# A graph layer on one core: row loads addressed by byte offsets, both row-fetched tiles in one pair, and other first and last stages

## The diff under test

1. The host hands the row numbers of both row-fetched tiles over in one array. In the first stage they are loaded, multiplied by 1,024 on VectorE and stored to HBM as byte offsets. A row load takes its address from such an offset in a byte view of the table. SyncE reads 32 offsets at a time into registers, ScalarE 16.
2. The two row-fetched tiles of a block, so far one in the second and one in the last group of eight pairs, are now one pair of the second group, multiplied by one instruction. GpSimd leaves out two tiles there and gathers one more in the last group: 60 in a block, as before.
3. `aggT` is zeroed by VectorE and ScalarE alone; ScalarE reads a zero column.
4. The last pair of output tiles goes through the loop's form of projection and store during the last edge tiles. The last four gathers have a semaphore each, and the last two tiles are multiplied and summed one by one. The last projection is of one tile and reads `aggT` itself. The bias of the output is added in PSUM just ahead of `x`, two VectorE operations in a row.

```diff
+        table_bytes = node_table.bitcast(U8).rearrange("n d -> (n d)")
+        row_at = nc.dram_tensor("row_at", (NBLK + 2, 2 * P), I32, kind="Internal").ap()
...
+        def row_in_table(byte):
+            return table_bytes[bass.ds(byte, ROW)].rearrange("(a n) -> a n", a=1)
...
+                if v == 11:
+                    sp.dma_start(row_calc, src_rows).then_inc(rows_listed, 16)
...
+                if v == 21:
+                    sp.wait_ge(rows_scaled, 1)
+                    sp.dma_start(row_at, row_calc).then_inc(row_at_stored, 16)
...
             def fetch_rows(z, first, rows=16):
-                for p in range(first, first + rows, 8):
-                    _, at = nc.values_load_multi_w_load_instructions(
-                        hand_idx[0:1, z, p:p + 8], engines=[nc.sync.engine], min_val=0, max_val=N - 1,
-                        skip_runtime_bounds_check_because="src holds row numbers of x")
-                    for k in range(8):
-                        sp.dma_start(hand[p + k:p + k + 1, z, :], node_table[bass.ds(at[k], 1), :]
-                                     ).then_inc(hand_landed[z], 16)
+                for n in range(first, first + rows):
+                    if n % SPLOAD == 0:
+                        held[0] = nc.values_load_multi_w_load_instructions(
+                            sp_idx[0:1, z, n:n + SPLOAD], engines=[nc.sync.engine], min_val=0, max_val=(N - 1) * ROW,
+                            skip_runtime_bounds_check_because="src holds row numbers of x")[1]
+                    sp.dma_start(row_pair[z][n:n + 1, 0, :].bitcast(U8), row_in_table(held[0][n % SPLOAD])
+                                 ).then_inc(sp_landed[z], 16)
...
-            pool.memset(agg_flat[:, 0:ZP], 0.0).then_inc(agg_zero, 1)
...
-            def gather_block(b, by_act):
+            def gather_block(b):
                 for c in range(4):
                     pool.wait_ge(idx_staged, 4 * b + c + 1)
-                    gather(b, c, 0, 7 if c == 1 and by_act else 8)
-                    gather(b, c, 1, 8 if c < 3 else 6 if isinstance(b, int) and b == 0 else 5)
+                    gather(b, c, 0, 6 if c == 1 and not (isinstance(b, int) and b == 0) else 8)
+                    gather(b, c, 1, 6 if c == 3 else 8)
...
             gather(NBLK, 0, 0)
-            gather(NBLK, 0, 1, 4)
+            pool.wait_ge(msg_ready, 32 * NBLK - 2)
+            pool.sem_inc(gather_turn, 1)
+            for t in range(4):
+                pool.indirect_dma_start(out=gathered[:, 1, t, :], out_offset=None, in_=node_table,
+                                        in_offset=bass.IndirectOffsetOnAxis(ap=src_stage[:, 0, 8 + t:9 + t], axis=0)
+                                        ).then_inc(tail_landed[t], 16)
...
+            copy_aT(NBLK)
             for j in range(2):
                 seed(IT - 1, j)
+            store_out(NBLK)
...
-            act.wait_ge(last_go, 1)
-            nc.scalar.copy(aT_sb[:].rearrange("p h t n -> p h (t n)"),
-                           aggT[:, :, EARLY * PER:(EARLY + 1) * PER]).then_inc(last_aT, 1)
...
-            nc.vector.memset(agg_flat[:, ZP:ZD], 0.0).then_inc(agg_zero, 1)
+            nc.vector.memset(zero_col[:], 0.0).then_inc(zero_set, 1)
+            nc.vector.memset(agg_flat[:, 0:ZD], 0.0).then_inc(agg_zero, 1)
...
+                if v == 17:
+                    dve.wait_ge(rows_listed, 16)
+                    nc.vector.tensor_scalar(row_calc, row_calc, float(ROW), None, ALU.mult).then_inc(rows_scaled, 1)
...
+                if (c, u, r) == (1, 1, 1) and turn:
+                    z, turns = turn
+                    dve.wait_ge(sp_landed[z], 16 * P * turns)
+                    dve.wait_ge(act_landed[z], 16 * P * turns)
+                    rows = row_pair[z]
...
+            def add_x(total, ready):
+                sums = ps_B[:].rearrange("p (t d) -> p t d", t=2)
+                nc.vector.tensor_tensor(sums, sums, bias2[:, 2, :, :], ALU.add).then_inc(out_biased, 1)
+                dve.wait_ge(out_biased, total)
+                nc.vector.tensor_tensor(out_sb[:], sums, x_res, ALU.add).then_inc(ready, 1)
...
+            def last_half(t):
+                dve.wait_ge(tail_landed[t], 16)
+                nc.vector.tensor_tensor(msg[:, 1, t % 2, :], ps_E[1][:, t % 2, :], gathered[:, 1, t, :], ALU.mult
+                                        ).then_inc(tail_msg, 1)
...
+                if j == 2:
+                    pe.wait_ge(aT_ready, NBLK - 1)
+                    out_product(ps_B, lambda h, t: aT_sb[:, h, t, :]).then_inc(out_mm, 1)
+            for t in range(2):
+                pe.wait_ge(tail_msg, t + 1)
+                for h in range(H):
+                    last = nc.tensor.matmul(ps_A[0][:, h, 0:WIN], msg[:, 1, t, h * P:(h + 1) * P], sel[:, 0, 2 + t, :],
+                                            start=False, stop=(t == 1), skip_group_check=True)
+            last.then_inc(seg_done, 1)
...
-            pe.wait_ge(last_aT, 1)
-            out_product(ps_B, lambda h, t: aT_sb[:, h, t, :]).then_inc(last_mm, 1)
-            pe.wait_ge(last_tile_aT, 1)
-            out_product(ps_E[0][:].rearrange("p t d -> p (t d)"), lambda h, t: hT_sb[:, 0, h, :], tiles=1
-                        ).then_inc(last_mm, 1)
+            pe.wait_ge(last_go, 1)
+            out_product(ps_E[0][:].rearrange("p t d -> p (t d)"),
+                        lambda h, t: aggT[:, h, (NT - 1) * P:NT * P], tiles=1).then_inc(last_mm, 1)
```

More of the change, by code:

```diff
@@ L5, with gnn_program @@
 QUAD = 4 * TE
-def gnn_program(nc, x, src, src_raw, src_hand, src_act, dst, base, edge, w_node, b_node, w_edge, b_edge, w_out, b_out, out):
+def gnn_program(nc, x, src, src_raw, src_rows, dst, base, edge, w_node, b_node, w_edge, b_edge, w_out, b_out, out):
     import concourse.bass as bass
@@ L39, in gnn_program @@
     NCUT = 256
-    ZP, ZD, ZA = 2048, 5120, 2048
+    ROW = 4 * D
+    SPLOAD, ACTLOAD = 32, 16
+    ZD, ZA, ZB = 4096, 2048, 2560
     assert GE == TPG * TE and D == 2 * P and NT == 2 * NPAIR + 1 and NQ == 13
     assert IT == 4 * NBLK + 1 and KQ == 4 * (IT - 1) + 3 and G == 2 * IT and NTILE == 16 * IT
-    assert EARLY == NPAIR - 1 and AW >= N + WIN and ZD + 4 * ZA == H * AW and ZA <= ZD
+    assert EARLY == NPAIR - 1 and AW >= N + WIN and ZD + 2 * ZA + 2 * ZB == H * AW
     assert src.shape[1] == 64 * (NBLK + 1) and src_raw.shape[1] == RAW
@@ L186, in gnn_program @@
         raw_landed = sem("raw_landed")
-        hand_idx_loaded = [sem(f"hand_idx_loaded{z}") for z in range(2)]
+        zero_set = sem("zero_set")
+        tail_landed = [sem(f"tail_landed{t}") for t in range(4)]
+        tail_msg = sem("tail_msg")
+        rows_listed = sem("rows_listed")
+        rows_scaled = sem("rows_scaled")
+        row_at_stored = sem("row_at_stored")
+        sp_idx_loaded = [sem(f"sp_idx_loaded{z}") for z in range(2)]
+        sp_landed = [sem(f"sp_landed{z}") for z in range(2)]
         act_idx_loaded = [sem(f"act_idx_loaded{z}") for z in range(2)]
@@ L190, in gnn_program @@
         act_idx_seen = sem("act_idx_seen")
-        hand_landed = [sem(f"hand_landed{z}") for z in range(2)]
         raw_stats = sem("raw_stats")
@@ L309, in edge_block @@
                             fetch_rows(1 - z, 32 * c + 16 * s)
-            load_hand_indices(1, 1)
-            load_hand_indices(2, 0)
+            sp.wait_ge(row_at_stored, 16)
+            load_sp_indices(1, 1)
+            load_sp_indices(2, 0)
             for z in range(4):
@@ L321, in _ @@
             load_edges(IT - 1, 1)
+            sp.wait_ge(out_ready, NBLK - 1)
+            sp.dma_start(x_res, rows_of(x, 2 * EARLY, 2)).then_inc(x_res_loaded, 16)
             sp.wait_ge(flag_ready, 1)
@@ L419, in _, with zero_sums @@
             nc.scalar.activation(eps_root[:], eps_col[:], ACT.Sqrt)
+            def zero_sums(at, n):
+                nc.scalar.copy(agg_flat[:, at:at + n], zero_col[:].to_broadcast([P, n])).then_inc(agg_zero, 1)
+            act.wait_ge(zero_set, 1)
+            zero_sums(ZD, ZA)
+            zero_sums(ZD + ZA, ZA)
             deviation(0)
@@ L457, in copy_aT @@
             def copy_aT(b):
-                act.wait_ge(flushed, 16 * b + 4)
+                act.wait_ge(flushed, 16 * b + (1 if isinstance(b, int) and b == NBLK else 4))
                 act.wait_ge(out_mm, b - 1)
@@ L467, in load_act_indices, with fetch_rows @@
             def load_act_indices(b, z):
-                act.dma_start(act_idx[:, z, :], src_act[bass.ds(b, 1), :]).then_inc(act_idx_loaded[z], 16)
+                act.dma_start(act_idx[:, z, :], row_at[bass.ds(b, 1), P:2 * P]).then_inc(act_idx_loaded[z], 16)
             held = [None]
-            def fetch_rows(z, first, rows):
+            def fetch_rows(z, first, rows=4):
                 for n in range(first, first + rows):
-                    if n % 8 == 0:
+                    if n % ACTLOAD == 0:
                         held[0] = nc.values_load_multi_w_load_instructions(
```

(108 more changed lines are left out.)

51 lines of the change are left out of this document (24 added, 27 removed).

## The program it belongs to

```python
h = jnp.maximum(_layernorm(x, axis=-1), 0.0)
node_t = h @ W_node + b_node
edge_t = edge_attr_128 @ W_edge + b_edge
messages = node_t[src] * edge_t
aggregated = jax.ops.segment_sum(messages, dst, num_segments=6250)
x = x + aggregated @ W_out + b_out
```

## Where the time went without the edit

| what | us |
|---|---|
| time, median of three (2010.94 to 2013.69) | 2013.31 |
| the profiled execution's own time | 2010.38 |
| its span | 2008.6 |
| GpSimd: 1,514 indirect gathers of node rows, busy, 0.95 each | 1437.8 |
| GpSimd: idle time ahead of these gathers | 486.2 |
| TensorE matmul busy | 1727.0 |
| TensorE waiting for edge features, 73 times | 163.2 |
| VectorE busy | 931.4 |
| ScalarE busy, without the issuing of DMAs | 583.2 |
| last output projection of two tiles, start to end | 3.38 |

### Its profile

How to read it: one execution, slowest core, us unless ns; L and a number is a source line. 1 busy time by engine, 2 the same in 40 slices (tenths; PEclk the granted TensorE clock), 3 DMA queues, 4 the chain that set the end, 5 groups by cost and what they waited for, 6 DMA issues and landing times.

```text
span 2008.6 us, 55198 instructions
## 1 busy us (share of the span) xinstructions
PE 1727.0 (86%) x10471; PEld 1572.1 (78%) x10471; DVE 931.4 (46%) x2155; ACT 583.2 (29%) x1027; POOL 1488.7 (74%) x1574
## 2 busy tenths in 40 slices
PE   8789898898898888898888898898888888888997
PEld 6678787787787888787887887787887787877886
DVE  6354444444444444444444454444444444544543
ACT  6522232222222232232232222222222222222231
POOL 7677777777777777777777777777777777777774
PEclk9899899998998998898998999998998998999998
DMA  9755555555555555555555555555555555555553
GB/s 301 250 156 172 156 172 172 173 169 171 172 160 182 173 157 174 172 170 173 173 166 173 168 175 172 167 175 173 167 171 172 163 167 170 164 173 173 165 186 115
DMA packets 138045, 349.09 MB, mean 174 GB/s; under 512 B 36196, under 2 KB 56960, under 8 KB 137728
## 3 DMA queue, kind: packets, MB, share of 16 engines
q0 software_dynamic: 75072, 205.10, 34.9%
q1 hardware_dynamic: 50206, 132.09, 19.8%
q10 hardware_dynamic: 12450, 9.20, 1.5%
HBM read 333.42 MB, written 12.82 MB: 172 GB/s over the span
## 4 chain that ended last, share of the span: by engine, by line
SPq 25%; PE 22%; issue 18%; ACTq 14%; DMA 8%; POOL 5%; DVE 3%; ACT 3%; DVEq 1%; POOLq 0%
SPq L291 17%; ACTq L478 12%; PE ps_E L899 10%; PE ps_A L913 10%; SPq L287 5%; POOL gathered L366 5%; DMA e_sb<-in_edge 4%; ACT ps_E L438 3%; DMA gathered<-node_table,src_stage 2%; DVE msg L690 2%; SPq L279 2%; DMA x_ring<-in_x 1%; ACTq L475 1%; PE ps_B L940 1%; PE ps_E L873 1%
## 5 line engine op out<-in xcount | busy, mean ns | idle before, releaser
L366 POOL DMA_INDIRECT gathered<-node_table,src_stage x1514 | 1437.8, 950 | 486.2 <-issue 413.7
L899 PE MATMUL ps_E<-we_sb,e_sb 128*128 128x256 f32 x3224 | 933.1, 415 | 175.1 <-DMA e_sb<-in_edge 163.2
L913 PEld LDWEIGHTS ps_A<-sel,msg 128*128 128x128 f32 x6448 | 905.9, 204 | 153.1 <-DVE msg L690 63.3
L913 PE MATMUL ps_A<-sel,msg 128*128 128x80 f32 x6448 | 877.9, 282 | 88.2 <-DVE msg L690 88.0
L438 ACT COPY ps_E<-bias 128x512 f32<-128x512 f32 x802 | 472.4, 589 | 1242.4 <-issue 629.6
L899 PEld LDWEIGHTS ps_E<-we_sb,e_sb 128*128 128x128 f32 x3224 | 593.8, 204 | 244.4 <-issue 112.4
L690 DVE TENSOR_TENSOR msg<-ps_E,gathered 128x512 f32<-128x512 f32 x733 | 500.9, 683 | 236.5 <-DMA gathered<-node_table,src_stage 120.0
L699 DVE TENSOR_TENSOR aggT<-aggT,ps_A 128x160 f32 x403 | 129.6, 322 | 604.9 <-PE ps_A L913 581.8
L650 DVE TENSOR_TENSOR sel<-ps_I,rel 128x320 f32<-128x320 f32 x403 | 193.9, 481 | 42.2 <-issue 37.9
L703 DVE COPY src_stage<-src_all 128x16 int32 (+1 forms) x100 | 18.7, 187 | 153.7 <-ACT aT_sb L460 153.7
L353 POOL DMA_INDIRECT raw<-in_x,src_early x50 | 47.4, 949 | 15.1 <-issue 15.1
(11 more groups left out here) (72 smaller groups left out, 289.2 us busy)
## 6 DMA issues: line engine op xcount, KB each, us to landing
e_sb<-in_edge SPq DMA_DIRECT2D x202, 512.0 KB
hand<-node_table SPq DMA_DIRECT2D x3072, 1.0 KB
act_hand<-node_table ACTq DMA_DIRECT2D x1536, 1.0 KB
x_ring<-node_table ACTq DMA_DIRECT2D x1536, 1.0 KB
gathered<-node_table,src_stage POOLq DMA_INDIRECT x1514
x_ring<-in_x SPq DMA_DIRECT2D x12, 512.0 KB, 6.6
node_table<-msg SPq DMA_DIRECT2D x24, 256.0 KB, 5.3
x_ring<-in_x SPq DMA_DIRECT2D x23, 256.0 KB
```

The costliest lines, as they stand in the source:

```text
L366: pool.indirect_dma_start(out=gathered[:, s, j, :], out_offset=None, in_=node_table, in_offset=bass.IndirectOffsetOnAxis(ap=src_stage[:, c ...
L899: last = nc.tensor.matmul(ps_E[j % 4][0:TE, t, :], e_sb[:, (j // 4) % 2, c * TE:(c + 1) * TE], we_sb[:], start=False, stop=True, skip_grou ...
L913: last = nc.tensor.matmul(ps_A[u % 2][:, h, 0:WIN], msg[0:TE, j % 4, t, h * P:(h + 1) * P], sel[0:TE, u % 2, 2 * r + t, :], start=(r == 0 ...
```

## Measured

Faster: a run takes 1.2% less time than it did.

The changed kernel takes 1986.39 us (median of four, 1984.57 to 1989.86), the kernel before 2012.12 us (median of four, 2007.85 to 2013.69). The ratio is 0.9877, 95% interval 0.9856 to 0.9899: 1.2% faster, some 26 us.

The account below looks back on a forecast made before the run. GpSimd was taken to bound the loop, with a gather every 1.25 us. The loop's 8 us and the end's 6 us sum to 14 us: 2013.3 falls to 1999.5 us, range 1992 to 2007.

Parts of the forecast that it names:

- the gathers' shadow: In the loop: the other 155 us that TensorE waited for edge features were said to be hidden behind GpSimd's gathers.
- SyncE's 71 us in a block: SyncE's eight groups fill some 71 of a block's 75 us; cheaper row loads should cut that by a quarter or more.
- the loop's term: Stalls between gathers in the loop: 8 us of about 16 counted as won, most of it where the loop starts.
- the 16 us: In the loop: what GpSimd's 63.9 us of waits for VectorE's messages hold beyond 0.30 us each, about 16 us.
- the waits under issue: GpSimd's 413.7 us of idle time under issue: about 11 us lie beyond 0.30 us each.
- The rival: Paired tile and two output additions stall gathers 0.8 us in each of 24 blocks: about 2019 us; slower given chance 0.07.
- The end: After the last gather: one tile's sum saves about 2 us, no `aggT` copy and one projected tile about 4 more.
- The start: The first stage, ahead of the loop, was said to stay as it is.

## Afterwards

### Why the prediction was right in direction and too small in size

**The main cause.** As far as the runs show it, the cheaper addressing of the row loads made the gain: it gave SyncE and ScalarE slack, and GpSimd's gathers, which set the pace at 1.25 us each, were no longer held up. SyncE's waiting for TensorE, its spare time, rose from 73.2 to 469.6 us, and the steps between gathers that were too long fell from 22.2 us to none in blocks 1 to 24. With the addressing alone undone on both engines, and the pair, the earlier wait and the new ends kept, the kernel took 2014.3 us, as long as before (ratio 1.001, 0.9987 to 1.0033), where the changed kernel takes 1986.4, and 23.6 us of such steps were back. How much of those 27.9 us is the price of the addressing itself stays open, because ScalarE's pause at each turn of its loop was 1.7 to 2.0 us longer in that run than in the others (5.2 us in the mean, for 3.1 to 3.5), and the stalls lie only in the blocks that those turns begin.

**What was right.** The forecast said that GpSimd bounds the loop although the chain of waits shows SyncE, that 1,514 gathers stay, and that only the stalls between them can be won. The trace after confirms it: the mean step is 1.253 us, and the chain now shows GpSimd first, at 32% of the span, with SyncE at 1%. TensorE's wait for edges fell by 161 us, from 163.2 to 2.1, while the loop gained 21.3: most of that wait did lie in the gathers' shadow. The row loads became cheaper by nearly what was forecast, a quarter or more of SyncE's 71 us in a block: 16 of them took 5.1 us in place of 7.65, and with the register loads some 15 us of the 71 were saved, a fifth.

**The step that failed** is the size of the loop's term: "I count 8 us of the 16 as won, most of it where the loop starts". The loop won 21.3 us, and nearly all of it in blocks 1 to 24, where 22.2 us of too long steps went to none; the first block gave 1.0 us. Two things were misjudged. (A small slip beside it: 14 us less than 2013.3 is 1999.3 us and not 1999.5.)

First, half of the 16 us was left standing, as if the change did not touch it. All of the stalls of blocks 1 to 24 are gone in the changed kernel. The wait that shows ScalarE's part stood in the list of waits, VectorE's 153.7 us for the copy of the finished sums, 23 times; only SyncE's was priced. With ScalarE's old addressing alone that wait returned in full (156.0 us), with SyncE's alone not at all (65.6 us).

Second, the waits under issue were left out without a reason. Ten of them in the loop, 4.0 us beyond 0.305 us each and up to 2.1 us long, were not fixed cost; they vanished with the 15.4 us of long waits for VectorE's messages.

**How the two engines combine.** With SyncE's old addressing alone the kernel took 1986.7 us, with ScalarE's alone 1990.9 us, with both 2014.3 us. Together they cost far more than their sum. Two readings fit, and no run separates them. By the first, the gather buffer and VectorE's lead absorb one late engine and not two: VectorE's waiting for gathers, a measure of its lead, was 562.8, 255.9 and 213.9 us in the three. By the second, it is ScalarE's pause at its loop's turn: 5.2 us in the mean of ten with both undone, 3.1 with ScalarE's alone, some 20 us in all, where the too long steps of blocks 1 to 24 differ by 18.0 (23.6 and 5.7). No run changed the depth of the buffer or the length of the loop's body, and why the pause grew is open. Half of the change is enough: byte offsets read 8 at a time took 1989.6 us, row numbers read 32 and 16 at a time 1989.7, both with hardly a stall in blocks 1 to 24.

**The rival.** The pairing was feared for a wait on both engines' rows at once and for two output additions in a row, about 2019 us. No such stall is in the trace after. Whether the pairing or the earlier wait helped is only half answered. With SyncE waiting again for the last messages of each block the changed kernel took 1985.9 us, so with the new addressing the earlier wait is worth nothing. With the old addressing, pair and earlier wait brought the time no lower than before; yet the 8.6 us of stalls at the second group's first gather were gone there, and longer ones at the third group, with the longer pauses, stood in their place. The pairing alone was never undone.

**The end** was forecast at 6 us and gave 3.2. From last product to last flush 2.1 us were saved, about as forecast, from flush to store 2.8 of about 4. There the clock was left out: the four matmuls of the one-tile projection took 2.07 us at a granted clock of 0.50, after two idle stretches of 1.3 us each, where they had taken 1.03 at 1.00. Left out too was that the work moved into the tail, a projection of two tiles and two output additions of 0.69 us, stands on TensorE and VectorE when the last rows land. The last product began 5.6 us after the last gather in place of 3.4, and that took 2.2 us back. The last 0.5 us came behind the last store.

**The start** stayed as forecast: the first gather began at 71.94 us in place of 72.06.

### What to carry to other kernels

When one engine sets the pace, list its stalls by place in the loop, not only by the releaser's name, and ask of every engine that feeds it how much slack it has in one round. Costs of two such engines need not add: here the old addressing cost 0.3 and 4.5 us on one engine alone and 27.9 on both. Before an experiment's loss is put down to its edit, look in its trace for what else changed; here it was a pause that the edit does not name. Register arithmetic and register loads ahead of a small DMA are part of its price: here the arithmetic made a row load of 0.41 us out of one of 0.33, the loads of 8 values another 4 us a block, and either half of the saving was enough. Work moved into a tail to shorten it must not stand ahead of the last data on the engines that handle them.

### What the runs showed of the hardware

ScalarE and SyncE run a loop whose body holds two blocks, and each turn of it costs them a pause. On ScalarE in the kernel after, first in the middle of a body and then at its turn:

```profile
1512.15 1.22 ACTq L508 DMA_DIRECT2D pair_rows<-node_table  x4
1513.63 0.23 ACTq L498 DMA_DIRECT2D x_ring<-row_at  x1
...
1587.07 1.25 ACTq L508 DMA_DIRECT2D x_ring<-node_table  x4
1591.22 0.25 ACTq L498 DMA_DIRECT2D x_ring<-row_at  x1
```

Between the last row load and the index load of the next block lie 0.26 us in the middle and 2.90 us at the turn; over the loop the pause at the turn is 2.9 to 3.6 us on ScalarE and 3.0 to 3.6 on SyncE. Before the change ScalarE's were as long, 3.0 to 3.6 us, and 15.9 of the 22.2 us of too long steps lay in blocks that begin a body; with the slack of the changed kernel the same pauses cost nothing. The 20 too long steps of GpSimd's, 23.6 us, that the old addressing on both engines brought back in blocks 1 to 24 all lie in such blocks. In that run ScalarE's pause was 4.4 to 6.2 us; with ScalarE's old addressing alone, where ScalarE runs the same program, it was 2.9 to 3.4. Why it was longer stays open. The Trainium skill, page "Runtime: NRT & Kernel Launch", section "Instruction fetch mechanics", says that a taken branch to a target outside the window already fetched stalls the engine for a fetch by DMA. The place of the pauses agrees; no run here shortened the body to show it.

A register load of 8 values took 0.78 us on SyncE and one of 32 took 2.07: 0.054 us for each further value, on a fixed part of about 0.35 us. The same section of that page of the Trainium skill gives about 200 ns for each register, and the page speaks there of loads from HBM; these loads, from on-chip memory, took about 97 ns a register by 8 and 65 by 32.
